# Inverse square roots of three variances: powers on GpSimd, or exp(-0.5 ln v) on ScalarE

**Profiler page.** One profiled execution on the slowest core, in us unless ns is written; L12 is line 12 of the kernel. 1 busy time (PEld: TensorE's weight loads), 2 busy tenths in 40 slices (PEclk: granted clock), 3 DMA queues, 4 the chain that ended last, 5 costly groups with the idle time before them and its releaser, 6 DMA issues.

```text
span 1285.0 us, 26854 instructions
## 1 busy us (share of the span) xinstructions
PE 1054.2 (82%) x6730; PEld 918.3 (71%) x6730; DVE 744.5 (58%) x2904; ACT 686.9 (53%) x2013; POOL 660.0 (51%) x612
## 2 busy tenths in 40 slices
PE   4688898888898898987566999999999999999100
PEld 2467777777676776775456999999999999999000
DVE  5357877767777776776442444444444444444588
ACT  1257767657677666675324555555555555555000
POOL 0012566667666666686673555555555555555100
PEclk9999999889999998998757999999999999999655
DMA  6000121022211121011122222222222222221695
GB/s 270 33 33 34 49 65 58 32 68 67 67 58 61 60 64 42 32 37 33 38 79 75 74 68 71 72 69 73 70 70 73 65 73 68 72 69 52 242 326 218
DMA packets 50019, 102.16 MB, mean 80 GB/s; under 512 B 12412, under 2 KB 30854, under 8 KB 49696
## 3 DMA queue, kind: packets, MB, share of 16 engines
q1 hardware_dynamic: 30816, 58.95, 14.8%
q0 software_dynamic: 16832, 34.12, 7.9%
q10 hardware_dynamic: 2304, 8.39, 1.6%
HBM read 57.72 MB, written 44.60 MB: 80 GB/s over the span
## 4 chain that ended last, share of the span: by engine, by line
PE 61%; issue 11%; DVE 9%; POOL 8%; DMA 3%; ACT 3%; DVEq 1%; POOLq 0%; SPq 0%; ACTq 0%
PE psum L369 57%; POOL slots_dram L1368 6%; PE psum L372 4%; ACT arena L649 3%; DMA out_dram<-arena 3%; POOL arena L1329 1%; DVE arena L1304 1%; DVE arena L1014 1%; DVE arena L1309 1%; DVE arena L1043 1%; DVE arena L974 1%; DVE arena L1019 0%; DMA arena<-y_dram 0%; DVE arena L1074 0%; DVE arena L987 0%
## 5 line engine op out<-in xcount | busy, mean ns | idle before, releaser
L369 PE MATMUL psum<-arena 128*128 128x128 f32 (+2 forms) x4264 | 664.0, 307 | 13.4 <-DVE arena L988 8.4
L369 PEld LDWEIGHTS psum<-arena 128*128 128x128 f32 x4264 | 607.8, 196 | 53.8 <-DVE arena L988 11.6
L649 ACT ACTIVATE arena<-psum 128x128 f32<-128x128 f32 (+4 forms) x647 | 272.6, 455 | 411.9 <-PE psum L372 293.1
L1411 POOL DMA_INDIRECT y_dram<-arena x270 | 268.7, 995 | 247.3 <-DVE arena L1282 187.6
L1368 POOL DMA_INDIRECT slots_dram<-xn,pos x256 | 257.8, 1007 | 78.6 <-issue 78.3
L649 ACT ACTIVATE arena<-psum,arena 128x256 f32<-128x256 f32 x540 | 237.8, 474 | 3.8 <-PE psum L369 2.1
L1329 POOL TENSOR_TENSOR arena<-arena,m_half 128x1 f32<-128x1 f32 (+2 forms) x48 | 96.6, 2013 | 127.2 <-DVE arena L962 94.4
L1282 DVE TENSOR_TENSOR arena<-psum,arena 128x256 f32<-128x256 f32 x135 | 57.3, 425 | 156.6 <-PE psum L369 156.6
L1262 DVE COPY arena<-w_all 128x512 f32 x135 | 73.9, 547 | 91.7 <-ACT arena L649 76.0
L372 PE MATMUL psum<-cst,arena 128*128 128x128 f32 x526 | 90.2, 279 | 40.8 <-ACT arena L649 23.8
L369 PE MATMUL psum<-wkc,arena 128*128 128x256 f32 (+1 forms) x512 | 111.7, 352 | 0.0
(11 more groups left out here) (141 smaller groups left out, 944.5 us busy)
## 6 DMA issues: line engine op xcount, KB each, us to landing
arena<-slots_dram SPq DMA_DIRECT2D x135, 132.0 KB, 2.1
arena<-y_dram SPq DMA_DIRECT2D x32, 512.0 KB, 5.6
arena<-in_x SPq DMA_DIRECT2D x16, 512.0 KB, 4.3
t_all<-in_xt SPq DMA_DIRECT2D x16, 512.0 KB
out_dram<-arena ACTq DMA_DIRECT2D x16, 512.0 KB, 5.1
y_dram<-arena POOLq DMA_INDIRECT x270, 2.3
w_all<-in_w SPq DMA_DIRECT2D x2, 2048.0 KB, 13.4
slots_dram<-xn,pos POOLq DMA_INDIRECT x256
```

What stands on the lines that cost most here:

```text
L369: return nc.tensor.matmul(o, lhsT, rhs, start=start, stop=stop)
L649: return nc.scalar.activation(o, i, f, **kw)
L1411: g.indirect_dma_start(y_dram, bass.IndirectOffsetOnAxis(ap=XS[q][:, j, P:P + 1].bitcast(U32), axis=0), YS[q % 2][:, j, :], None, bounds_c ...
```

**Old kernel.**

| what | before |
|---|---|
| median of 3 runs | 1284.13 us (1281.33 to 1287.9) |
| the profiled execution, its span | 1286.8 us, 1285.0 us |
| busy: PE, DVE, ACT, POOL | 1054.2, 744.5, 686.9, 660.0 us |
| chain that ended last, shares | PE 61%, issue 11%, DVE 9%, POOL 8%, DMA 3%, ACT 3% |
| of these, L1368 (scatter) and L1329 (power) on POOL | 6%, 1% |
| powers by `m_half` at L1329, 48 of them | 96.6 us, 2013 ns each in the mean |
| 150 to 550 us: PE, DVE, ACT, POOL busy | 351.96, 298.98, 270.35, 271.33 of 400 us |
| Exp of 128x8 on ACT | 237 ns |
| output projection of the second block starts on the chain at | 304.53, 341.49, 376.57, 413.41 us |

**Computes.**

```python
x = x + L0_conv(_gn(x), wq, wk, wv)          # group norm, linear attention with 8 heads
t = _to_tokens(x)
t = t + L1_attn(_ln_t(t), W_qkv, b_qkv, W_out, b_out)   # squared, normalised queries and keys
t = t + L1_ffn(_ln_t(t), Wr, br, ln_g, ln_b, W1, b1, W2, b2)   # layer norm inside, top 2 of 8 experts

def _gn(v, G=32, eps=1e-05):     # per image and group: (g - m) / sqrt(var + eps)
def _ln_t(v, eps=1e-05):         # per token: (v - m) / sqrt(var + eps)
# inside L1_ffn once more: xn = (xt - mu) * rsqrt(var + LN_EPS)
```

**Modification.** The three steps `a_group_var`, `b_norm` and `c_norm` leave GpSimd. ScalarE gets `a_group_var`, `b_rstd` and `c_rstd`, each an Ln into a small buffer of its own, a wait for that on a semaphore, and an Exp with scale -0.5. They stand at the head of ScalarE's turn, behind `b_key_fourth`, and behind `b_transpose(1)`. One table set, natural_log_exp_and_others, is loaded by hand at the start, and the one of Gelu ahead of the second stage. GpSimd keeps the two powers of +0.5 and the scatter, in their order.

```diff
@@ ScalarE
+            nc.scalar.preload_act_table_set("natural_log_exp_and_others")
             act.wait_ge(ready, 1)
+
+            def a_group_var(n, h, p):
+                act.wait_ge(gn_var, n + 1)
+                act_of(ln_a, gve, ACT.Ln).then_inc(log_a, 1)
+                act.wait_ge(log_a, n + 1)
+                if some(n):
+                    act.wait_ge(g_ready, n)
+                act_of(grs, ln_a, ACT.Exp, scale=-0.5).then_inc(gn_rstd, 1)
+
+            def b_rstd(n, h, p):
+                act.wait_ge(lnb_ve, n + 1)
+                act_of(ln_b, veB, ACT.Ln).then_inc(log_b, 1)
+                act.wait_ge(log_b, n + 1)
+                if some(n):
+                    act.wait_ge(u_ready, n)
+                act_of(rB, ln_b, ACT.Exp, scale=-0.5).then_inc(lnb_r, 1)
+
+            def c_rstd(n, h, p):
+                act.wait_ge(lnc_ve, n + 1)
+                act_of(ln_c, pwC, ACT.Ln).then_inc(log_c, 1)
+                act.wait_ge(log_c, n + 1)
+                if some(n):
+                    act.wait_ge(lnc_sc, n)
+                act_of(rC, ln_c, ACT.Exp, scale=-0.5).then_inc(lnc_r, 1)
...
             def turn_body(im):
+                if im[1]:
+                    a_group_var(*im[1])
                 if im[3]:
                     b_query_norm(*im[3])
...
                 if im[3]:
                     b_key_fourth(*im[3])
+                if im[2]:
+                    b_rstd(*im[2])
                 if im[1]:
                     a_query(*im[1])
...
                 if im[2]:
                     b_transpose(1)(*im[2])
+                if im[3]:
+                    c_rstd(*im[3])
                 if im[1]:
                     a_key_value(1)(*im[1])
...
             PX, PH = psum[:, 0, 0:SLOTS], psum[:, 1:5, 0:SLOTS]
+            nc.scalar.preload_act_table(ACT.Gelu)
             act.wait_ge(tab_ready, 1)
@@ GpSimd
-            def a_group_var(n, h, p):
-                pool.wait_ge(gn_var, n + 1)
-                if some(n):
-                    pool.wait_ge(g_ready, n)
-                power(grs, gve, m_half).then_inc(gn_rstd, 1)
-
-            def b_norm(n, h, p):
-                pool.wait_ge(lnb_ve, n + 1)
-                if some(n):
-                    pool.wait_ge(u_ready, n)
-                power(rB, veB, m_half).then_inc(lnb_r, 1)
...
-            def c_norm(n, h, p):
-                pool.wait_ge(lnc_ve, n + 1)
-                if some(n):
-                    pool.wait_ge(lnc_sc, n)
-                power(rC, pwC, m_half).then_inc(lnc_r, 1)
...
             def turn_body(im):
-                if im[1]:
-                    a_group_var(*im[1])
                 if im[5]:
                     scatter_rows(0)(*im[5])
...
                 if im[3]:
                     b_key_root(*im[3])
-                if im[2]:
-                    b_norm(*im[2])
                 if im[5]:
-                    scatter_rows(3)(*im[5])
...
-                if im[3]:
-                    c_norm(*im[3])
+                    for t in range(3, TILES):
+                        scatter_rows(t)(*im[5])
                 if im[2]:
                     b_query_root(*im[2])
```

More of the change, by code:

```diff
@@ L104, in build @@
         trib = sb("trib", [P], BF16)
-        m_half = sb("m_half", [16])
-        p_half = sb("p_half", [16])
+        ln_a, ln_b, ln_c = (sb(n, [w])[:, :] for n, w in (("ln_a", 1), ("ln_b", TILES), ("ln_c", 2 * TILES)))
+        p_half = sb("p_half", [TILES])
         tids = sb("tids", [TILES], I32)
@@ L240, in build @@
             sem(n) for n in "y_ready o_half o_ready".split())
+        log_a, log_b, log_c = (sem(n) for n in "log_a log_b log_c".split())
         x_in = [sem(f"x_in{i}") for i in range(2)]
@@ L937, in second_block @@
                 chain(last)
-                dv.wait_ge(prep_p, 2)
                 dv.wait_ge(tid_in, 16)
+                dv.wait_ge(prep_p, 1)
                 dv.drain().then_inc(prepped, 1)
@@ L1322, in _ @@
             g = nc.gpsimd
-            g.memset(m_half[:, :], -0.5).then_inc(prep_p, 1)
             g.memset(p_half[:, :], 0.5).then_inc(prep_p, 1)
-            pool.wait_ge(prep_p, 2)
+            pool.wait_ge(prep_p, 1)
             pool.wait_ge(ready, 1)
-            def power(o, i, e):
-                return g.tensor_tensor(o, i, e[:, 0:i.shape[1]], ALU.pow)
-            def a_group_var(n, h, p):
-                pool.wait_ge(gn_var, n + 1)
-                if some(n):
-                    pool.wait_ge(g_ready, n)
-                power(grs, gve, m_half).then_inc(gn_rstd, 1)
-            def b_norm(n, h, p):
-                pool.wait_ge(lnb_ve, n + 1)
-                if some(n):
-                    pool.wait_ge(u_ready, n)
-                power(rB, veB, m_half).then_inc(lnb_r, 1)
             def b_query_root(n, h, p):
@@ L1346, in b_query_root @@
                     pool.wait_ge(s_inv, n)
-                power(q4r, q4s, p_half).then_inc(qs_rt, 1)
+                g.tensor_tensor(q4r, q4s, p_half[:, :], ALU.pow).then_inc(qs_rt, 1)
             def b_key_root(n, h, p):
@@ L1352, in b_key_root @@
                     pool.wait_ge(kvo_ready, n)
-                power(nrt, KVT[:, P:P + 1], p_half).then_inc(kn_rt, 1)
-            def c_norm(n, h, p):
-                pool.wait_ge(lnc_ve, n + 1)
-                if some(n):
-                    pool.wait_ge(lnc_sc, n)
-                power(rC, pwC, m_half).then_inc(lnc_r, 1)
+                g.tensor_tensor(nrt, KVT[:, P:P + 1], p_half[:, 0:1], ALU.pow).then_inc(kn_rt, 1)
             def scatter_rows(t):
```

**After the run.** New time over old: 1.1727, so slower.

The changed kernel took 1504.64 us (1503.54 to 1509.75), the kernel before 1283.22 us beside it: a ratio of 1.1727, interval 1.1685 to 1.1769. The profiled execution has a span of 1502.9 us instead of 1285.0, and a mean granted TensorE clock of 0.840 instead of 0.913. Nearly all of the loss is in the first stage: up to its last work it takes 646 us before and 860 after; the second stage, with 3,599 matmuls in both, takes 639 and 643 us.

What follows compares the result with a forecast made beforehand. The prediction took the first stage's turns to be bound by a ring through TensorE, VectorE and ScalarE, not GpSimd. Three pair delays, about 11.5 us in each of 14 turns, add 161 us: 1445 us, range 1400 to 1485.

Steps and rivals of the forecast that it cites:

- Direction and order: First stage: slower at chance 0.94, as ScalarE's in-order queue waits at each new pair; group pair +6.6 us, second +4, third +1.9.
- +6.6 us: Group pair, first in ScalarE's turn: second key half ends some 9.3 us after the group variance instead of 2.7.
- +4 us: Second pair: first block's query waits for the variance, delaying TensorE's x26 group (3.9 us) and the output projection behind it.
- The sum of 12.5 us: All three pairs' delays together in one first-stage turn, about 11 to 12 us where the loop's boundary hid some.
- The third pair: Its input comes ahead of the first block's second key half; that, the sums and the attention start 1.9 us later.
- The number of turns: First stage: about 14 of the 21 turns have all three pairs, 14 x 11.5 = 161 us.
- GpSimd off the path: First stage: the three powers GpSimd loses per turn are nearly off the path, 1% of the chain, some 12 us.
- The way it might have ended faster, 1272 us: GpSimd's powers hold the ring and ScalarE's idle time swallows its waits: 12 us less; chance of faster 0.03.

**Why the prediction was wrong in its size.**

The main cause of the 221 us is the place of the three pairs of Ln and Exp in ScalarE's queue, which is worked in order: with the same pairs on ScalarE, moved to where their inputs had already come, the kernel took 1280.31 us, as before. A part of the loss came with TensorE's clock, which was low behind the new waits: with the pairs left where the change put them, and TensorE given products in its waits that nobody uses, the kernel took 1433.94 us instead of 1504.64.

- **Direction and order: right.** The forecast was that each pair would make ScalarE stand still until a variance came from VectorE, and that the pair of the group norm (the group pair), at the head of the turn, would cost the most. The trace after shows waits of 9.01 us for the group pair, 4.56 for the second (the layer norm of the second attention) and 1.62 for the third in one turn.
- **The step that failed: the sizes of two terms of the sum, "+6.6 us" in a turn for the group pair and "+4 us" for the second pair, as neither had a place for a lower clock.** The first added up ScalarE's own steps and put TensorE's work between them at nothing; the second took TensorE's 26 matmuls ahead of the output projection at 3.9 us, as before the change. The first measured 8.4 to 8.7 us: from the group variance to the end of the second key half, which TensorE computes and ScalarE reads, 11.1 and 11.4 us, against 2.7 before. The second measured 5.2 to 5.3: from the second variance to the output projection 7.9 against 2.7 us, and 9.8 against 4.5 in turns that hold the loop's end. TensorE stands idle for 6.33 and 4.46 us in the new waits, and in the same turn these two stretches have a granted clock of 0.56 and 0.58, where they had 1.00 and 0.98 before. ScalarE then waits 2.16 us for TensorE's slow products ahead of the second key half, and the 26 matmuls took 7.42 us in one turn and 5.58 in the next. The sum of 12.5 us, brought to 11.5 for the loop's end, was 14.9 (51.2 less 36.3).
- **With the clock held, the terms come out near the forecast.** With TensorE kept at work in the waits the two were 6.2 and 3.6 us in a turn without the loop's end. The whole then took 1433.94 us where the forecast was 1445, but that nearness is in part luck: TensorE's output projection ran faster there too, 4.5 us against 6.1 before the change, which the forecast did not count. The range of 1400 to 1485 us had no room for a clock that falls.
- **The third pair: +1.9 us forecast.** From the end of the output projection to the attention a turn takes 10.3 us instead of 8.6, so +1.7: right.
- **The number of turns: about 14 forecast.** The span grew by 217.9 us, which is 14.6 times the 14.9 us of a turn.
- **GpSimd off the path: right.** It lost 97 us of work and the time did not fall, not even with the pairs in their good places (ratio 0.998, interval 0.9943 to 1.0018). The three powers took 0.56, 2.38 and 3.11 us each in the mean, and an Ln and an Exp together 0.4; the powers held 1% of the chain of waits, and taking them off it gained nothing that shows.
- **The way it might have ended faster, 1272 us:** it needed the powers to hold the ring of engines and the waits to fit into ScalarE's idle time. With nearly all of the waits gone the kernel took 1280.31 us, as before, so a gain from the lost powers does not show; and with the change the waits came ahead of work that TensorE stood idle for.

On the clock, the rows first: in the trace after, TensorE's last matmul ahead of the first wait starts at 427.16 us and takes 0.38; from 429 to 432 us it does nothing and the granted clock is 0.50, the lower of its two levels, 1.2 of 2.4 GHz. In the kernel with products added in the waits it is 1.00 through the whole turn from 420.7 to 465.8 us. The Trainium skill, "TensorE: Matmul & The Clock Gate", section "What's actually happening", says that the throttled state is the default and activity lifts it. The trace agrees.

On the table set: both kernels have two loads of 1,283 ns, one for each stage, so the change added no load. The Trainium skill, "ScalarE: Activation LUTs", section "Table sets: the hidden batching unit", names natural_log_exp_and_others as the set that holds both ln and exp. The trace agrees, with no load between the Ln and the Exp of a pair.

**What to carry to other kernels.**

When work moves to another engine, price the wait at its new place in that engine's queue, not only its duration: three pairs of 0.4 us in a turn cost 221 us here, and nothing a few steps later. The timelines of the engine that writes the input and of the one that is to read it tell where it has already come. Where a change makes TensorE stand still, put the durations after the wait at the lower clock into the upper end of the range. Where a loop holds several turns, compare a turn with the same one of the loop: here the unlike ones would have shown 7.1 us for the second pair, and the like ones show 5.3. Ask first whether anybody waits for the result that gets faster.

**What the runs showed of the hardware that was not expected.**

Work without use on TensorE made the changed kernel faster. The 20 products added per turn, in the two waits for ScalarE, brought PE's busy time from 1127.0 to 1163.5 us and the time from 1504.64 to 1433.94 us, while the granted clock from 150 to 600 us rose from about 0.81 to 0.99.

After the change the low clock moves from turn to turn: the output projection ran at 1.00 in the turn at 406.73 us, and its first bias product took 0.60 us in the next turn, at 457.76, where it had taken 0.39. The 26 matmuls ahead of the output projection alternate between 7.42 us, in turns that hold the loop's end, and 5.58, while the turns stay 51.0 to 51.4 us long: what one stretch loses another gives back.
